# A graph network's fused kernel: another order of VectorE's work in the sort's steps with a two-pass exponential

### What is the reference?

```python
edge_sum = segment_sum(edge_attr, src, num_segments=50000)
h = elu(concatenate([x, edge_sum], axis=1) @ W0 + b0)
h = elu(h @ W2 + b2)
y = x + h @ W3 + b3
out = (y - mean(y)) / sqrt(var(y) + 1e-5)      # per row
```

### What was edited?

In the steps for which `spared(c)` holds, apart from steps 1, 4 and 6, whose own orders are set further down, the parts of VectorE's step come in another order, with an empty part ahead. `run` calls one piece of the sort after each part. Before, the order was root of a pair (`scale`), piece, first layer, piece, scaling (`output`), piece, second layer, piece. Now it is piece, root, piece, scaling, piece, first layer, piece, second layer. In steps whose words were turned by TensorE, the sort's pieces begin one part later in both orders.

```diff
                 parts = [scale, first_layer, output, second_layer]
+                if spared(c):
+                    parts = [lambda: None, scale, output, first_layer, second_layer]
                 if c == 1:
```

### Where does the old version spend its time?

The page is one execution under the profiler, slowest core; times in us unless marked ns, Lnnn a source line. Parts: engine busy times, 40 slices in busy tenths (PEclk is TensorE's granted clock), DMA queues, the critical chain, the costliest instruction groups (busy, mean ns, idle before and its releaser), DMA issues.

```text
span 545.1 us, 10035 instructions
## 1 busy us (share of the span) xinstructions
PE 509.5 (93%) x2881; PEld 363.1 (67%) x2881; DVE 459.0 (84%) x1216; ACT 418.5 (77%) x1534; POOL 372.5 (68%) x311
## 2 busy tenths in 40 slices
PE   7798889888997999999999999999999999999980
PEld 4466566565675767777777777777777777777670
DVE  7988888898899888898888988887888888888781
ACT  4788778878885888778778778787877877877770
POOL 6787777777744787778777777777675443333355
PEclk8999999999998999999999999999999999999996
DMA  5678989888775997776666665544445343332121
GB/s 161 189 211 247 284 264 276 262 240 248 224 245 167 272 255 207 211 200 188 187 187 184 189 180 168 143 144 136 127 135 146 122 129 118 95 105 85 57 81 51
DMA packets 87756, 96.98 MB, mean 178 GB/s; under 512 B 26403, under 2 KB 56595, under 8 KB 87703
## 3 DMA queue, kind: packets, MB, share of 16 engines
q1 hardware_dynamic: 58375, 70.67, 41.8%
q0 software_dynamic: 28896, 25.29, 19.0%
q10 hardware_dynamic: 432, 0.39, 0.2%
HBM read 58.10 MB, written 45.04 MB: 189 GB/s over the span
## 4 chain that ended last, share of the span: by engine, by line
PE 71%; DVE 15%; ACT 6%; issue 5%; POOLq 1%; POOL 1%; DMA 1%; SPq 0%; DVEq 0%; ACTq 0%
PE z_ps L663 16%; PE z_ps L664 16%; PE l_ps L617 15%; PE l_ps L653 14%; PE side_ps L579 4%; PE l_ps L628 4%; DVE h L1022 3%; DVE e L1020 3%; DVE o_sb L1053 3%; ACT sq L760 2%; PE side_ps L645 2%; DVE net L904 1%; DVE net L905 1%; ACT e L743 1%; ACT xT L731 1%
## 5 line engine op out<-in xcount | busy, mean ns | idle before, releaser
L663 PE MATMUL z_ps<-center,xT 128*128 128x128 f32 (+1 forms) x986 | 191.1, 276 | 3.5 <-DVE o_sb L1053 3.4
L664 PE MATMUL z_ps<-w3c,h 128*128 128x128 f32 (+1 forms) x986 | 190.8, 275 | 0.0
L760 ACT ACTIVATE sq<-z_ps 128x128 f32<-128x128 f32 (+1 forms) x493 | 129.8, 280 | 77.4 <-PE z_ps L664 77.0
L663 PEld LDWEIGHTS z_ps<-center,xT 128*128 128x128 f32 (+1 forms) x986 | 155.1, 191 | 45.0 <-issue 42.0
L487 POOL DMA_INDIRECT out_dram<-pair_edge,target_i x100 | 121.5, 1215 | 92.1 <-issue 87.8
L468 POOL DMA_INDIRECT pair_edge<-pairs_dram,edge_i x100 | 124.7, 1247 | 43.0 <-issue 29.9
L664 PEld LDWEIGHTS z_ps<-w3c,h 128*128 128x128 f32 (+1 forms) x986 | 149.5, 192 | 0.0
L458 POOL DMA_INDIRECT x_early<-in_x_dram,src_i x100 | 123.0, 1230 | 32.4 <-issue 30.2
L653 PE MATMUL l_ps<-h,w 128*128 128x512 f32 (+1 forms) x248 | 128.6, 600 | 0.3 <-DVE h L1022 0.3
L738 ACT ACTIVATE e<-l_ps,bias 128x512 f32<-128x512 f32 (+1 forms) x150 | 102.5, 684 | 21.2 <-PE l_ps L653 14.8
L1022 DVE SCALAR_TENSOR_TENSOR h<-l_ps,neg_bias,e 128x512 f32<-128x512 f32 (+1 forms) x150 | 111.2, 741 | 5.3
(11 more groups left out here) (144 smaller groups left out, 465.7 us busy)
## 6 DMA issues: line engine op xcount, KB each, us to landing
out_dram<-o_sb SPq DMA_DIRECT2D x98, 256.0 KB, 3.9
x_sb<-x_items_dram SPq DMA_DIRECT2D x97, 256.0 KB, 4.4
pairs_dram<-x_early SPq DMA_DIRECT2D x25, 250.0 KB
keyB<-key_rows_dram SPq DMA_DIRECT2D x25, 250.0 KB, 4.6
pairs_dram<-in_edge_attr_dram SPq DMA_DIRECT2D x24, 256.0 KB
x_early<-in_x_dram,src_i POOLq DMA_INDIRECT x100, 5.1
pair_edge<-pairs_dram,edge_i POOLq DMA_INDIRECT x100, 4.6
out_dram<-pair_edge,target_i POOLq DMA_INDIRECT x100
```

The lines of the kernel that those rows point to most:

```text
L663: T.matmul(z, xT[:, c % X, j * q:(j + 1) * q], center[:], start=True, stop=False)
L664: mm = T.matmul(z, h2[:, c % H, j * q:(j + 1) * q], w3c[:], start=False, stop=True)
L760: t = A.activation(sq[0:q, c % 2, j, :], z_ps[c % Z][0:q, j * P:(j + 1) * P], ACT.Square, scale=float(P) ** -0.5, accum_out=ssq[0:q, r % R ...
```

### How fast was the old version?

| what | value |
|---|---|
| median of three runs | 548.86 us (547.47 to 550.75) |
| profiled execution, its own time | 546.92 us |
| its span in the trace | 545.1 us |
| TensorE (PE) busy | 509.5 us, 93% |
| VectorE (DVE) busy | 459.0 us, 84% |
| ScalarE (ACT) busy | 418.5 us, 77% |
| GpSimd (POOL) busy | 372.5 us, 68% |

### What was predicted before the run?

A loop over TensorE, ScalarE and VectorE was taken to bound the sort's steps; six rounds at about 1.0 us plus three waits at about 0.3 gave 6 to 7 us, less a little: 542.5 us, range 537.5 to 548.0.

### Did it help?

The kernel needs nearly the same time, 0.48% less.

| | median | lowest to highest | runs |
|---|---|---|---|
| kernel before | 547.61 us | 545.52 to 550.84 | 20 |
| changed kernel | 546.55 us | 540.67 to 553.68 | 20 |

The ratio after to before is 0.9952, with a 95% interval of 0.993 to 0.9975: half a per cent faster, some 2.6 us (0.0048 x 547.61). The forecast was 542.5 us (537.5 to 548.0), a gain of 6.4 us. So the sign is right, the time lies in the range, and more than half of the gain is missing.

The account below looks back on a forecast made before the run.

Parts of the forecast that it names:

- a loop through VectorE: In the sort's steps: no engine is full; TensorE waits 9.3 us for VectorE's comparisons, VectorE 8.8 us for ScalarE's second pass.
- the first layer may come some tenths later without harm: VectorE's first layer ends some tenths later, but TensorE wants its output only two steps on, so it is off the path.
- The slower ending that was priced at 553 us: In some seven steps without a wait to fill, the first layer comes later and TensorE waits some 0.6 us each.
- The sum of 6 to 7 us for the waits: Gain in the sort: six rounds at about 1.0 us, and three earlier waits worth about 0.3 us each.
- the lead lasts to the end: After the sort's rounds TensorE sets the pace, so the time gained is kept until the kernel ends.
- I take off a little for the transfers: Small unstated deduction from the gain, because the transfers were busy at 0.88 already.
- which don't speed up: GpSimd's x fetches keep their pace; they share the small unstated deduction from the gain.
- the chance of 0.70: Chance given to the changed kernel being faster by over 0.5%.
- the class that had 0.21: Outcome within 0.5% of the kernel before, chance 0.21; slower by over 0.5% had 0.09.

### Why was the prediction right in its sign and too large in its size?

The main cause of the outcome: the new order takes away VectorE's wait for ScalarE's second pass and is worth 5.8 us between items 8 and 48, but more than half of that is lost again because loads of x then come late. They stand in the sync engine's queue behind copies that wait for GpSimd's fetches. With these copies issued three steps later and nothing else changed, the new order took 539.87 us instead of 544.88, while the old order with the same edit took 547.89 us, as much as without it (548.08). Of these 5.0 us, 3.4 lie between items 8 and 48. Another 1.1 lie ahead of item 8, where the granted clock of the first 20 us was 0.91 in the one trace and 0.83 in the other; what set that stays open.

- That the stage was bound by a loop through VectorE, with the wait for ScalarE's second pass on it: right. The wait was 8.8 us in nine times between 20 and 160 us and is 0.3 us now; TensorE's wait for the sort's words went with it, from 9.3 us to 0.4. With attribute copies taken out of the old order, both waits and the time stayed (546.79 us), so those copies did not bound the kernel before, and what the new order then gained shows that the loop did.
- That the first layer may come some tenths later without harm: right. TensorE's weight loads waited for h for 1.7 us in all in the changed kernel (1.2 at the third layer, 0.5 at the second), against 0.8 in the kernel before. The slower ending that was priced at 553 us, TensorE waiting for first and second layers, did not happen.
- The sum of 6 to 7 us for the waits: nearly borne out where the loads come earlier. With the copies of fetched rows issued three steps later the new order needs 161.83 us from item 8 to item 48 and the old one 167.61, 5.8 us apart; the medians of the two are 8.0 us apart, of which about 1.2 us is ahead of item 8 in these two traces.
- That the lead lasts to the end: right behind the sort. From dense item 48 to dense item 96 the kernel before takes 303.49 us (202.20 to 505.69) and the changed one 303.37. Inside the sort it failed: the lead was won between items 8 and 16 (31.11 us against 33.98) and then no more was won (83.81 us against 83.67 from item 16 to item 36).
- The step that failed is the term "I take off a little for the transfers" and for GpSimd's x fetches, "which don't speed up". A little meant about half a microsecond; it was 3.4 us between items 8 and 48, and 5.0 us by the medians. Transfers and fetches were named, but they were sized by the busy share of the transfers and not by what the loads wait behind. That little room was left could have been read from the trace of before: fetches allow one step in about 4.1 us, the old order took 4.2, the sync engine was already waiting for fetches for 14.4 us, and from the load of item 22 to that of item 28 its own rows filled 24.5 of 25.8 us. Those waits cost nothing as long as the loads had time in hand. In the changed kernel they were much the same up to 84 us (16.6 us against 14.1), but TensorE, now faster, had used up the time in hand by item 16 or so. From 84 to 140 us there was no such wait in the queue, yet its own rows (24.0 of 25.3 us in the same six loads) kept it from catching up, and TensorE waited 5.2 us in all for loads.
- Of the two suspects in that term, the waits for fetches weigh more than the amount of traffic, though not by much. Without attribute copies the new order took 542.18 us and TensorE still waited 4.5 us for loads; with these copies kept and only the copies of fetched rows moved back, it took 539.87 us. With both it took 539.4 us. From item 16 to item 36 it needed 83.81 us as it was, 80.67 without attribute copies, 79.54 with late copies and 78.30 with both: either edit alone brings more than half of what both bring.
- That the time lies in the range says little: the kernel before, at 547.61 us beside the result, lies in it too. The change of 0.48% falls just short of the half per cent that had the chance of 0.70, into the class that had 0.21; its interval (0.25 to 0.7%) reaches into both.

How the waits are read hangs on one point. In these traces the wait for the fetches is not in the copy's own row: the copy at 83.60 us lasts 0.28 us, and the 1.30 us before it are empty. The Trainium skill says so too (Perfetto Trace Analysis, section "DMA Instruction — HWDGE (DVE, Sync)"): the profiled time of such an instruction begins when its semaphores are satisfied and ends when the sequencer is free, and the sequencer does the waiting. So an issuing engine's idle gaps count as much as its rows.

### What carries over to other kernels?

When a change speeds up the engine that sets the pace, look next for the producer whose pace is fixed (here a fetch every 1.53 us) and at what stands behind it in an in-order queue; compare its pace per step with the pace that is hoped for, not its busy share. Add up that queue's own rows per step as well: here they filled 24.0 of 25.3 us, so a delay early in the queue was not made up later. A transfer that waits for a slow producer should be issued only when that producer is surely done: placed three steps later it cost nothing here (547.89 us against 548.08 in the old order), and loads that the main loop needs no longer stood behind that wait. A wait that costs nothing today, because loads have time in hand, is the first to cost when the loop gets faster.

### What did the runs show of the hardware that was not expected?

The row of a load on the sync engine differs by what was issued just ahead of it. In the changed kernel, in order of time:

```profile
83.60 0.28 SPq L395 DMA_DIRECT2D pairs_dram<-x_early  x1
83.94 2.33 SPq L375 DMA_DIRECT2D x_sb<-x_items_dram  x1
...
86.85 0.51 SPq L400 DMA_DIRECT2D pairs_dram<-in_edge_attr_dram  x1
87.41 0.68 SPq L375 DMA_DIRECT2D x_sb<-x_items_dram  x1
...
89.24 0.64 SPq L395 DMA_DIRECT2D pairs_dram<-x_early  x1
89.92 3.85 SPq L375 DMA_DIRECT2D x_sb<-x_items_dram  x1
```

Behind a copy from on-chip memory into the pairs the load holds the engine for 2.33 and 3.85 us, behind an attribute copy for 0.68 us, though the load is the same 256 KB each time. With late copies this stays so (3.16, 0.63 and 3.54 us for the three loads from 80 to 91 us). These long rows are what fills the engine's time, so that it does not make up for a wait. They are long where the load follows the copy at once: in the new order with late copies and without attribute copies, where the loads wait for a free slot first, the six loads next behind such a copy between 20 and 60 us were issued at least 2.2 us after it and took 0.34 to 0.45 us each. What in the copy causes it was not tried.
